# Attention on stacked split heads: casts, sums, subtractions and value products a turn later, four batches in flight

## The diff under test

A stage SPLIT is put between the jobs and the loads. The cast and the difference of a batch are done a turn after its jobs; the sum of its keys too, while that of its queries moves to later in the turn of its jobs. The loads move to two turns after the jobs, the scores to three, and both halves of the value products to four. TensorE has its first job ahead of the first score step, and the jobs and value products stand between other steps than before. The queries and keys buffers are cleared by GpSimd and VectorE, not GpSimd alone, and TensorE no longer waits for that.

```diff
--- before.py
+++ after.py
@@ -582,8 +582,7 @@
         block = ctx.enter_context(nc.Block())
         JOBS, PAIRS = 4, HM // 2
         STEPS = PAIRS * PIECES
-        JOB_AT = {0: 0, 1: 1, 3: 2, 4: 3}
-        SCORE, LAST = 2, 3
+        SPLIT, STACK, SCORE, LAST = 1, 2, 3, 4
         SKEW = LAST
 
         def strip_rows(kind, m):
@@ -593,33 +592,33 @@
 
         @block.sync
         def _(sp):
-            sp.wait_ge(cleared, 3)
+            sp.wait_ge(cleared, 4)
 
             def turn(t, par, lo, hi):
                 q = (par + 1) % 2
-                if lo <= 1 <= hi:
-                    b = t - 1
+                if lo <= STACK <= hi:
+                    b = t - STACK
                     wait(sp, s1_done, (b - 1) * STEPS)
                     for qk in range(2):
                         sp.wait_ge(spill_out[qk], b * 16 + 16)
                         for k in range(SLOTS):
-                            sp.dma_start(stacked[qk][q][k:P:ROOM_FOR, :, :, :].bitcast(FP32),
-                                         spilled[q, qk, SLOT_PARTS[k][qk]].rearrange("(g r) kind t -> r g kind t", g=HS)).then_inc(stacked_in[q], 16)
-                if lo == 0:
-                    wait(sp, v_done, t - 1)
-                    sp.dma_start(xT[:, par, :], n_sb[:, bass.ds(t * T, T)]).then_inc(xT_in[par], 16)
-                    if at(t - 1):
-                        sp.wait_ge(stacked_in[par], (t - par) * (SLOTS * 16))
+                            sp.dma_start(stacked[qk][par][k:P:ROOM_FOR, :, :, :].bitcast(FP32),
+                                         spilled[par, qk, SLOT_PARTS[k][qk]].rearrange("(g r) kind t -> r g kind t", g=HS)).then_inc(stacked_in[par], 16)
+                    wait(sp, v_done, b - 1)
+                    sp.dma_start(xT[:, par, :], n_sb[:, bass.ds(b * T, T)]).then_inc(xT_in[par], 16)
+                if lo <= SPLIT <= hi:
+                    b = t - SPLIT
+                    if at(b - 1):
+                        sp.wait_ge(stacked_in[q], (b - q) * (SLOTS * 16))
                     for qk in range(2):
-                        sp.wait_ge(rest_done, 2 * t + qk + 1)
-                        sp.dma_start(spilled[par, qk].rearrange("part p kind t -> p part (kind t)"),
+                        sp.wait_ge(rest_done, 2 * b + qk + 1)
+                        sp.dma_start(spilled[q, qk].rearrange("part p kind t -> p part (kind t)"),
                                      split[:, qk, :, :, :].rearrange("p part kind t -> p part (kind t)").bitcast(FP32)).then_inc(spill_out[qk], 16)
             turns(sp, turn, B, SKEW)
 
         @block.tensor
         def _(pe):
             pe.wait_ge(consts_in, 48)
-            pe.wait_ge(cleared, 3)
 
             def job(t, j):
 
@@ -675,28 +674,31 @@
                 last.then_inc(pv_done, 1)
 
             def turn(t, par, lo, hi):
+                q = (par + 1) % 2
                 scoring = lo <= SCORE <= hi
+                if lo == 0:
+                    job(t, 0)
                 for k in range(STEPS):
                     if scoring:
-                        scores(t - SCORE, par, k)
-                    if lo == 0 and k in JOB_AT:
-                        job(t, JOB_AT[k])
-                    if k == 2 and lo <= LAST <= hi:
-                        values(t - LAST, (par + 1) % 2, 1)
-                    if k == 3 and scoring:
-                        value_rows(t - SCORE, par)
-                    if k == 5 and scoring:
-                        values(t - SCORE, par, 0)
+                        scores(t - SCORE, q, k)
+                    if lo <= LAST <= hi and k in (0, 2):
+                        values(t - LAST, par, k // 2)
+                    if lo == 0 and k in (1, 3, 4):
+                        job(t, (k + 2) // 2)
+                    if scoring and k == 3:
+                        value_rows(t - SCORE, q)
             turns(pe, turn, B, SKEW)
 
         @block.vector
         def _(dve):
+            for i in range(2):
+                dve.memset(keys[i][:, :, :, :].bitcast(FP32), 0.0).then_inc(cleared, 1)
             dve.wait_ge(consts_in, 48)
 
             def turn(t, par, lo, hi):
                 for k in range(STEPS):
-                    if lo == 0 and k in JOB_AT:
-                        j = JOB_AT[k]
+                    if lo == 0 and k in (0, 1, 3, 4):
+                        j = (k + 1) * 2 // 3
                         qk, kind = divmod(j, 2)
                         if kind == 0:
                             wait(dve, rot_done, 2 * (t - 1) + qk + 1)
@@ -717,10 +719,9 @@
             for i in range(2):
                 last = pool.memset(vpad[i][:, :], 0.0)
             last.then_inc(cleared, 1)
-            for qk in range(2):
-                for i in range(2):
-                    last = pool.memset(stacked[qk][i][:, :, :, :].bitcast(FP32), 0.0)
-                last.then_inc(cleared, 1)
+            for i in range(2):
+                last = pool.memset(queries[i][:, :, :, :].bitcast(FP32), 0.0)
+            last.then_inc(cleared, 1)
             pool.wait_ge(consts_in, 48)
 
             def turned(t, qk):
@@ -735,9 +736,14 @@
                 pool.tensor_tensor(split[:, qk, 1, :, :], rot[:, qk, :, :], split[:, qk, 0, :, :].bitcast(FP32), ALU.subtract).then_inc(rest_done, 1)
 
             def turn(t, par, lo, hi):
+                if lo <= SPLIT <= hi:
+                    rest(t - SPLIT, 0)
+                    turned(t - SPLIT, 1)
                 for k in range(STEPS):
-                    if lo == 0 and k in (2, 5):
-                        turned(t, k // PIECES)
+                    if lo <= SPLIT <= hi and k == 3:
+                        rest(t - SPLIT, 1)
+                    if lo == 0 and k == 4:
+                        turned(t, 0)
                     if lo <= SCORE <= hi:
                         pair, piece = divmod(k, PIECES)
                         wait_apart(pool, prod_done, (t - SCORE) * STEPS + k + 1, passed)
@@ -745,14 +751,12 @@
                         tile = prod[:, pair, piece, :, :].rearrange("p i (a c) -> p (i a) c", c=width)[:, :, 0:P]
                         pool.affine_select(tile, tile, pattern=[[0, 2 * PIECE // width], [1, P]], compare_op=ALU.is_ge, fill=0.0,
                                            base=0, channel_multiplier=-1).then_inc(masked, 1)
-                    if lo == 0 and k in (3, 5):
-                        rest(t, k // 4)
             turns(pool, turn, B, SKEW)
 
         @block.scalar
         def _(act):
             act.wait_ge(consts_in, 48)
-            act.wait_ge(cleared, 3)
+            act.wait_ge(cleared, 4)
 
             def high(t, qk):
 
@@ -761,25 +765,28 @@
                 act.copy(split[:, qk, 0, :, :], rot[:, qk, :, :]).then_inc(high_done, 1)
 
             def turn(t, par, lo, hi):
+                q = (par + 1) % 2
                 scoring = lo <= SCORE <= hi
+                if lo <= SPLIT <= hi:
+                    high(t - SPLIT, 0)
                 for k in range(STEPS):
                     if scoring:
-                        n = (t - SCORE) * STEPS + k
+                        b = t - SCORE
+                        n = b * STEPS + k
                         wait(act, prod_done, n - 1)
                         act.wait_ge(s2_done, n + 1)
                         act.copy(second[:, k % 2, :, :], s2_ps[:, :, :]).then_inc(second_out, 1)
-                    if k == 2 and lo <= LAST <= hi:
-                        act.wait_ge(pv_done, (t - LAST + 1) * PAIRS)
-                        act.activation(n_sb[:, bass.ds((t - LAST) * T, T)], yT_ps[:, 0, :], ACT.Copy, scale=1.0 / (DK * DK)).then_inc(yT_out, 1)
-                    if lo == 0 and k == 3:
-                        high(t, 0)
-                    if k == 4 and scoring:
-                        wait(act, pv_done, (t - SCORE - 1) * PAIRS)
-                        act.wait_ge(v_done, t - SCORE + 1)
-                        act.copy(vpad[par][:, :].rearrange("p (n f) -> p n f", f=STRIP)[:, :, 0:DK],
-                                 yT_ps[:, 1, :].rearrange("p (n d) -> p n d", d=DK)).then_inc(v_out, 1)
-                    if lo == 0 and k == 5:
-                        high(t, 1)
+                        if k == 3:
+                            wait(act, pv_done, (b - 1) * PAIRS)
+                            act.wait_ge(v_done, b + 1)
+                            act.copy(vpad[q][:, :].rearrange("p (n f) -> p n f", f=STRIP)[:, :, 0:DK],
+                                     yT_ps[:, 1, :].rearrange("p (n d) -> p n d", d=DK)).then_inc(v_out, 1)
+                    if k == 2:
+                        if lo <= SPLIT <= hi:
+                            high(t - SPLIT, 1)
+                        if lo <= LAST <= hi:
+                            act.wait_ge(pv_done, (t - LAST + 1) * PAIRS)
+                            act.activation(n_sb[:, bass.ds((t - LAST) * T, T)], yT_ps[:, 0, :], ACT.Copy, scale=1.0 / (DK * DK)).then_inc(yT_out, 1)
             turns(act, turn, B, SKEW)
```

## The computation

```python
q1, k1, q2, k2 = rotary(x @ Wq1.T), rotary(x @ Wk1.T), rotary(x @ Wq2.T), rotary(x @ Wk2.T)
v = x @ Wv.T                                       # each reshaped to (B, T, 16, 8)
s1 = einsum('bqhd,bkhd->bhqk', q1, k1)
s2 = einsum('bqhd,bkhd->bhqk', q2, k2)
pattern = where(causal, s1 / 8 * (s2 / 8), 0.0)    # no softmax
y = einsum('bhqk,bkhd->bqhd', pattern, v)
```

## The kernel as it stood

| what | before |
|---|---|
| profiled execution, its own time | 1232.1 us |
| span of its trace | 1230.2 us |
| TensorE busy in the span | 906.5 us (74%) |
| VectorE busy | 735.6 us (60%) |
| GpSimd busy | 662.3 us (54%) |
| ScalarE busy | 536.6 us (44%) |
| granted TensorE clock, mean, 300 to 600 us | 0.85 |
| VectorE rotation L704, mean of one | 691 ns |
| GpSimd mask L746, mean of one | 787 ns |
| GpSimd sum L730 and difference L735, mean of one | 1268 and 1281 ns |
| ScalarE copy L770 and cast L761, mean of one | 1012 and 620 ns |

### Its profile

One profiled execution on the slowest core, in us unless ns is written; L12 is line 12 of the kernel. 1 busy time (PEld: TensorE's weight loads), 2 busy tenths in 40 slices (PEclk: granted clock), 3 DMA queues, 4 the chain that ended last, 5 costly groups with the idle time before them and its releaser, 6 DMA issues. The chain is left out here.

```text
span 1230.2 us, 25108 instructions
## 1 busy us (share of the span) xinstructions
PE 906.5 (74%) x6840; PEld 597.2 (49%) x6841; DVE 735.6 (60%) x2256; ACT 536.6 (44%) x1113; POOL 662.3 (54%) x769
## 2 busy tenths in 40 slices
PE   5577765278888888888888873566409999988885
PEld 1255544145555555555555543555305555554443
DVE  5248887236666666667666643777643444445776
ACT  6434544125555555555555542666504444431110
POOL 6267777646666666666676632677720000007885
PEclk9757785558888888888888865555559999999998
DMA  4000000055555555555555527554232222222322
GB/s 145 28 1 1 1 0 0 5 180 180 193 185 179 186 188 204 183 202 183 179 194 181 179 70 238 186 181 152 71 97 74 71 69 68 71 57 54 81 70 68
DMA packets 127402, 143.22 MB, mean 116 GB/s; under 512 B 12929, under 2 KB 79874, under 8 KB 127362
## 3 DMA queue, kind: packets, MB, share of 16 engines
q1 hardware_dynamic: 104114, 122.19, 30.2%
q10 hardware_dynamic: 19152, 12.17, 3.2%
q0 software_dynamic: 4096, 8.40, 2.4%
HBM read 79.79 MB, written 50.33 MB: 106 GB/s over the span
## 5 line engine op out<-in xcount | busy, mean ns | idle before, releaser
L712 DVE TENSOR_TENSOR prod<-s_ps,second_sb 128x1024 f32<-128x1024 f32 x192 | 232.5, 1219 | 55.6 <-ACT second_sb L770 55.5
L746 POOL TENSOR_SCALAR_AFFINE_SELECT prod<-prod 128x512 f32<-128x512 f32 (+1 forms) x192 | 151.1, 787 | 171.3 <-DVE prod L712 169.9
L770 ACT COPY second_sb<-s_ps 128x1024 f32<-128x1024 f32 x192 | 194.3, 1012 | 111.1 <-PE s_ps L653 107.0
L1410 POOL DMA_INDIRECT f_routed<-expert_results,f_place_at x64 | 69.8, 1090 | 225.8 <-DVE f_place_at L1366 208.5
L628 PE MATMUL job_ps<-n_sb,wproj 128*128 (+1 forms) x512 | 170.9, 463 | 15.7 <-POOL keys L722 9.9
L653 PE MATMUL s_ps<-queries,keys 32*128 32x256 f32 (+1 forms) x2048 | 126.5, 350 | 69.8 <-ACT second_sb L770 64.2
L704 DVE TENSOR_TENSOR rot_parts<-job_ps,rot_table 128x512 f32<-128x512 f32 x128 | 88.5, 691 | 135.9 <-PE job_ps L628 132.4
L653 PEld LDWEIGHTS s_ps<-queries,keys 32*128 32x128 f32 x2048 | 89.1, 224 | 131.6 <-ACT second_sb L770 101.6
L672 PE MATMUL yT_ps<-prod,vpad 128*32 128x256 f32 (+1 forms) x2048 | 129.3, 408 | 1.0 <-POOL prod L746 1.0
L628 PEld LDWEIGHTS job_ps<-n_sb,wproj 128*128 128x128 f32 x512 | 99.5, 216 | 48.8 <-issue 13.2
L1251 DVE TENSOR_TENSOR hid<-gu_ps,silu 128x256 f32<-128x256 f32 x95 | 40.3, 424 | 102.1 <-ACT silu L1275 102.1
(11 more groups left out here) (179 smaller groups left out, 1576.8 us busy)
## 6 DMA issues: line engine op xcount, KB each, us to landing
split_parts<-split SPq DMA_DIRECT2D x64, 512.0 KB, 2.8
queries<-split_parts SPq DMA_DIRECT2D x96, 256.0 KB, 3.4
keys<-split_parts SPq DMA_DIRECT2D x96, 256.0 KB, 4.1
xs<-expert_rows SPq DMA_DIRECT2D x95, 64.0 KB, 1.8
expert_results<-res ACTq DMA_DIRECT2D x95, 64.0 KB, 1.6
x_sb<-in_L_attn_x SPq DMA_DIRECT2D x16, 256.0 KB, 2.9
xT<-n_sb SPq DMA_DIRECT2D x32, 128.0 KB, 2.2
yT<-n_sb SPq DMA_DIRECT2D x16, 256.0 KB, 2.5
```

The lines of the kernel that those rows point to most:

```text
L712: dve.tensor_tensor(prod[:, pair, piece, :, :], s1_ps[k % 2][:, :, :], second[:, k % 2, :, :], ALU.mult).then_inc(prod_done, 1)
L746: pool.affine_select(tile, tile, pattern=[[0, 2 * PIECE // width], [1, P]], compare_op=ALU.is_ge, fill=0.0, base=0, channel_multiplier=-1) ...
L770: act.copy(second[:, k % 2, :, :], s2_ps[:, :, :]).then_inc(second_out, 1)
L1410: pool.indirect_dma_start(out=routed[:, par, k * D:(k + 1) * D], out_offset=None, in_=results[:, :], in_offset=bass.IndirectOffsetOnAxis(a ...
```

## Timing with the edit

Faster: a run takes 8.3% less time than it did.

The kernel after takes 1129.05 us (median of 4 runs, 1127.12 to 1130.9), the kernel before 1231.71 us in the same rounds: a ratio of 0.9167, 95% interval 0.9143 to 0.9191.

What follows compares the result with a forecast made beforehand. The order of TensorE's work and its waits was taken to bound the attention stage. 29 full turns 2.3 us shorter win 67 us; 8 lost, 5 won, 3 lost draining: minus 61, 53 kept, so 1180 us, 1156 to 1210.

Steps and rivals of the forecast that it cites:

- The wait goes: Attention stage: ScalarE's cast should lose its 2.15 us wait a turn for GpSimd's sum, and with it most low clock.
- a turn of 12.3 us: Attention stage: TensorE needs 11.5 us a turn at full clock; estimated turn 12.3 us, 2.3 us less.
- VectorE's fifth product: Attention stage: VectorE waits for three jobs inside a turn, and its fifth product lets TensorE begin the next turn.
- The discount: Whole kernel: of the summed gain of 61 us only 53 kept, for waits that can't be seen.
- Fill and drain: Attention stage's ends: 8 us lost in turns with jobs or scores alone, 3 in draining, 5 won at the clearing.
- The other side: the wait only moves: GpSimd's queue: sums and differences ahead of masks move the wait; turn stays 14.6 us, time 1239 us; slower 0.06.

## Looking back

### Why the prediction was right in its mechanism and wrong in its size

**The main cause.** On ScalarE a cast stood ahead of the next copy out of PSUM and waited once a turn, 2.15 us, for GpSimd's sum; TensorE idled 1.93 us for that copy and then ran the matmuls behind the gap at its lower clock. The sum had its inputs 1.9 us before it began (511.87, then 513.78), but stood behind a difference and a mask in GpSimd's list. The change lets the cast wait 0.23 us, and a turn falls from 14.6 to 11.0 us. Three runs pin it down. With the whole change but TensorE's old order the kernel took 1134.9 us, 96 of the 103 us won. With the whole change but one sum put behind the last mask, so that the cast waited 3.77 us, it took 1305.4 us. In the kernel before with only its loads and scores a turn later, and the clearing shared, the wait stayed and so did the time, 1233.2 us.

**The wait goes: right, by a thin margin.** It was forecast that a cast which reads a sum issued a turn or half a turn earlier would not wait, and that the low clock would go with the wait. ScalarE's idle time for the sum fell from 38.7 us to 5.4 us between 300 and 560 us, the granted clock of the stage rose from 0.85 to 1.00, and a value product that took 2.73 us takes 1.51. But the sum is not that old: in one turn of the kernel after it runs from 403.23 to 404.52, and its cast starts at 404.55. What is half a turn old is the sum's own input, which VectorE had written by 397.61. The sum waits for nothing but its place in GpSimd's list, and that place is just early enough.

**The step that failed: a turn of 12.3 us.** The prediction added up TensorE's listed durations to 11.5 us and put 0.8 us of waits on top. Both terms were too large. The listed durations of neighbouring groups overlap: a score step of 0.51 us is followed 0.44 us after its start by the next job (406.35, then 406.79, in the kernel after). In one turn of 11.03 us TensorE was busy 10.70 us, not 11.5. And the waits came to 0.33 us: VectorE's fifth product, which was to hold up the next scores, left TensorE idle once between 400 and 600 us. So a turn fell by 3.6 us where 2.3 were forecast; over 29 full turns that is 104 us, not 67. These 37 us are most of the 50 by which the forecast fell short.

**The discount: wrong.** Of the forecast sum of 61 us only 53 were kept, for waits that could not be seen. There were none of that size: 8 us more of the 50.

**Fill and drain: too dear.** 6 us in all were forecast to be lost (8 and 3 lost, 5 won). The full turns won 104 us and the whole 102.7, so the loss was 1 to 2 us, too little to be told from none. The losses came out as forecast: from its first job to its last copy of the attention output the stage took 498.1 us before (239.13 to 737.20) and 404.2 after (229.91 to 634.14), 93.8 less, so some 10 of the 104 us went into the added turns, where 11 were forecast. The gain was mis-sized: the first job starts 9.2 us earlier (229.91 for 239.13), where 5 were forecast. The second job, which waits for VectorE behind its clearing, starts 7.2 us earlier (234.88 for 242.03).

**The other side: the wait only moves.** GpSimd's longer queue was named as the way to become slower. It did not happen, since the sums find their inputs ready and end just as their casts come up. But it was the right place to look: with one sum two masks later in GpSimd's list the kernel took 1305.4 us, 176 us more. The Trainium skill (TensorE: Matmul & The Clock Gate, "Architectural detail") calls the queues of ScalarE and VectorE strictly first in, first out; the trace agrees for ScalarE, since a copy whose scores were done at 513.75 began at 515.60, behind a cast that had waited 2.16 us.

**What the prediction did not separate.** The 3.6 us are two costs of one gap. Between 300 and 560 us TensorE idled 1.95 us a turn before and 0.32 after, and the same matmuls of a turn kept it busy 12.63 us before and 10.66 after: 1.6 us of idle time and 2.0 of low clock. Two runs took the second away and left the cast's wait. With the gap filled by matmuls of constants, and the cast's wait still 2.16 us, the kernel took 1190.6 us and a turn 13.3 us: the clock alone is worth at least 41 us. TensorE's new order on the kernel before, with the cast still waiting 2.17 us, took 1178.1 us: one of its turns has 1.83 us of idle time, where one of the kernel before has 1.97, but in more pieces, and the clock stayed at 1.00. So that order alone brings about half the gain; on top of the rest of the change, which takes the gap away, it brings only 6 us. The Trainium skill (same page, "What's actually happening") says that the slow state is the default and activity lifts it, with 1.2 and 2.4 GHz as the two levels; the trace agrees, 0.55 of full speed over 3.8 us behind the gap and 1.00 in the kernel after.

**What depth is for.** With the sum moved ahead of a difference and a mask, and nothing deferred, the cast's wait fell to 0.36 us, but the kernel stopped at 1176.2 us: TensorE then waited up to 1.9 us at a time for the loads of the keys (400 to 600 us). In the kernel after it waits for no load in that stretch. The deferral takes away the cast's wait and gives the loads the turn that a shorter turn takes from them. The first is what the time before hung on; the second is what lets the gain through. Whether depth together with that reordering, and nothing deferred, would do as well was not run.

### What to carry to other kernels

Where an engine's list serves two pipelines, look for the entry that waits for another engine and stands ahead of one that the critical engine needs; then move the work that it waits for so far up in the other engine's list that it is over when the entry comes up, with inputs from earlier in the pipeline if it needs them. Price a gap on TensorE by two terms, the idle time and the matmuls that run behind it at the lower clock: here each was about half. Once such a wait goes, ask which transfer has less time now, and take TensorE's work from its busy time in a window at the full clock, not from a sum of listed durations, which overlap.

### What was not expected of the hardware

Giving TensorE useless work made the kernel 41 us faster: 2.75 us of matmuls of constants a turn held the clock at 1.00, where it had been 0.85 on average. With one order of the work 1.83 us of idle time in a turn of 12.7 us, its pieces 1.37 us and less, left the clock at 1.00; with another 1.93 us in one piece, in a turn of 14.6 us, did not.

A turn with less work can also be longer. At the end of the kernel after, the turns that have scores and values but no jobs take 12.4 and 14.4 us, by ScalarE's copies of the attention output, which come once a turn:

```profile
597.86 0.39 ACT L789 ACTIVATE n_sb<-yT_ps 128x256 f32<-128x256 f32 x1
...
610.23 0.39 ACT L789 ACTIVATE n_sb<-yT_ps 128x256 f32<-128x256 f32 x1 [0.40 <-PE yT_ps L671]
...
624.61 0.38 ACT L789 ACTIVATE n_sb<-yT_ps 128x256 f32<-128x256 f32 x1 [1.69 <-PE yT_ps L671]
```

The window from 610 to 630 us has a granted clock of 0.69 and TensorE busy for 14.4 of 20 us, while a full turn, with 4.5 us of jobs more, takes 11.0 us at a clock of 1.00. With no jobs between the score steps TensorE idles 5.6 of the 20 us and runs the rest at the lower average clock; how much each of the two adds was not measured apart.
